# Preparation and first state-space chunk reordered in a two-layer sequence kernel

### What does this kernel compute?

```python
mod = t @ Wm + bm                     # t: (2, 512); Wm: (512, 3072)
shift_a, scale_a, gate_a, shift_ff, scale_ff, gate_ff = jnp.split(mod, 6, axis=-1)
y_mod = _ln(y) * (1 + scale_a[:, None]) + shift_a[:, None]      # y: (2, 2048, 512)
a_y = _s5(y_mod, Lam_re, Lam_im, B_re, B_im, C_re, C_im, D_diag, log_step)
y = y + gate_a[:, None] * a_y
cond = t @ Wc + bc
scale_c, shift_c = jnp.split(cond, 2, axis=-1)
y_norm = _ln(y) * (1 + scale_c[:, None]) + shift_c[:, None]
y_mod = y_norm * (1 + scale_ff[:, None]) + shift_ff[:, None]
h = jax.nn.gelu(y_mod @ W1 + b1)
y = y + gate_ff[:, None] * (h @ W2 + b2)
# layer 1: gamma = w @ Wg.T + bg, beta = w @ Wb.T + bb, w = t
# h = gamma * (ln(y) * ln_g + ln_b) + beta; q, k, v of h; 16 heads of full attention; projection; h1 = out + y
# result = gamma * (ln(h1) * ln_g + ln_b) + beta + h1

def _s5(u, ...):
    Lam_bar = jnp.exp(Lam * jnp.exp(log_step))
    B_bar = ((Lam_bar - 1.0) / Lam)[:, None] * Bc
    xs = scan(Lam_bar, einsum('bld,pd->blp', u, B_bar))
    return 2.0 * einsum('blp,dp->bld', xs, Cc).real + D_diag * u
```

### Which lines change?

The order of the loads, of the matmuls and of VectorE's list in the preparation is new. The waits on the eight state-space loads are split in three. The ten rows are made in three groups (0 to 3; 8 and 9; 4 to 7), TensorE adds each bias with one more matmul against the identity, and ScalarE writes the rows out with the 1 added where it is needed; GpSimd's ten additions go. Inside the preparation now lie: the moments and inverse roots of chunks 0 and 1, chunk 0's normalisation, turning, modulation and split, the load of chunk 2, the load of the gate rows, and the four products of C with the gate. The same pieces leave the second block. Tiles of the state-space layer are allocated earlier for that, and some take the place of preparation tiles.

```diff
+            for n in range(2):
+                load_wm(n)
             for n, name in enumerate(("B_re", "B_im")):
-                sp.dma_start(b_in[:, n, :], a["L0_cond_" + name]).then_inc(ld_ssm, 16)
-            for n, name in enumerate(("C_re", "C_im")):
-                sp.dma_start(c_in[:, n], a["L0_cond_" + name].rearrange("(k d) p -> d k p", d=P)).then_inc(ld_ssm, 16)
-            sp.dma_start(d_rows[:, :], a["L0_cond_D_diag"].rearrange("(k p) -> k p", p=P)).then_inc(ld_ssm, 16)
-            for n in range(6):
-                sp.dma_start(wm[n][:, :, :], a["L0_cond_Wm"].rearrange("(k p) n -> p k n", p=P)[:, :, n * D:(n + 1) * D]).then_inc(ld_wm[n // 2], 16)
+                sp.dma_start(b_in[:, n, :], a["L0_cond_" + name]).then_inc(ld_b, 16)
+            for n in range(2, 4):
+                load_wm(n)
             for b in range(B):
                 for at, n, name in ((0, 6, "L0_cond_bm"), (6, 2, "L0_cond_bc"), (8, 1, "L1_cond_bg"), (9, 1, "L1_cond_bb")):
                     sp.dma_start(mod[b:b + 1, at:at + n, :], rows(a[name], n)).then_inc(ld_row, 16)
                 for at, name in enumerate(("L1_cond_ln_g", "L1_cond_ln_b")):
                     sp.dma_start(ln_gb[b:b + 1, at:at + 1, :], rows(a[name], 1)).then_inc(ld_row, 16)
-            sp.dma_start(wc[:, :, :], a["L0_cond_Wc"].rearrange("(k p) n -> p k n", p=P)).then_inc(ld_wc, 16)
+            sp.dma_start(x[0][:, :, :], a["x"][0, 0:CH].rearrange("(t p) d -> p t d", p=P)).then_inc(ld_x[0], 16)
+            for n, name in enumerate(("C_re", "C_im")):
+                sp.dma_start(c_in[n], a["L0_cond_" + name].rearrange("(k d) p -> d k p", d=P)).then_inc(ld_cd, 16)
+            sp.dma_start(d_rows[:, :], a["L0_cond_D_diag"].rearrange("(k p) -> k p", p=P)).then_inc(ld_cd, 16)
+            sp.dma_start(x[1][:, :, :], a["x"][1, 0:CH].rearrange("(t p) d -> p t d", p=P)).then_inc(ld_x[1], 16)
             for n, name in enumerate(("Wg", "Wb")):
                 sp.dma_start(wgb[n][:, :, :], a["L1_cond_" + name].rearrange("(m p) k -> p m k", p=P)).then_inc(ld_wgb, 16)
+            for n in range(4, 6):
+                load_wm(n)
+            for n in range(2):
+                sp.dma_start(wc[n][:, :, :], a["L0_cond_Wc"].rearrange("(k p) n -> p k n", p=P)[:, :, n * D:(n + 1) * D]).then_inc(ld_wc, 16)
+
+            sp.wait_ge(rows_copied, 4)
+            sp.dma_start(vec_dram[V_GATE_A], vec[:, V_GATE_A, :]).then_inc(gate_stored, 16)
+            sp.wait_ge(gate_stored, 16)
             for b in range(B):
-                sp.dma_start(x[b][:, :, :], a["x"][b, 0:CH].rearrange("(t p) d -> p t d", p=P)).then_inc(ld_x, 16)
-
+                sp.dma_start(gate[b][:, :], vec_dram[V_GATE_A, b:b + 1, :].broadcast_to((P, D))).then_inc(gate_ld, 16)
+            sp.wait_ge(norm_ready, TT)
+            sp.dma_start(x[0][:, :, :], a["x"][0, CH:2 * CH].rearrange("(t p) d -> p t d", p=P)).then_inc(x_ld[0], 16)
             sp.wait_ge(vec_ready, 1)
-            sp.dma_start(vec_dram.rearrange("v b d -> b v d"), vec[:, :, :]).then_inc(vec_stored, 16)
-            sp.wait_ge(vec_stored, 16)
-            sp.wait_ge(ld_x, 16 * B)
+            sp.dma_start(vec_dram[0:V_GATE_A].rearrange("v b d -> b v d"), vec[:, 0:V_GATE_A, :]).then_inc(vec_stored, 16)
+            sp.dma_start(vec_dram[V_GATE_F], vec[:, V_GATE_F, :]).then_inc(vec_stored, 16)
+            sp.wait_ge(gate_ld, 16 * B)
+            sp.wait_ge(vec_stored, 32)
...
-            pool.wait_ge(ld_row, 16 * 6 * B)
-            for n in range(10):
-                pool.wait_ge(sec_copied, n + 1)
-                pool.tensor_tensor(mod[:, n, :], sec[:, n % 2, :], mod[:, n, :], ALU.add).then_inc(sec_added, 1)
+            for k in range(KT):
+                pool.wait_ge(u_ready, 2 * (k + 1))
+                pool.tensor_tensor(u_lo[:, k, :], u[k % 2][:, :], u_hi[:, k, :].bitcast(F32), ALU.subtract).then_inc(ulo_ready, 1)
...
+            def project(group):
+
+                for k in range(KT):
+                    for n in GROUPS[group]:
+                        w = wm[n] if n < 6 else (wc[n - 6] if n < 8 else wm[n - 8])
+                        pe.matmul(projection(group, n), cond_t[:, k, :], w[:, k, :], start=(k == 0), stop=False)
+                pe.wait_ge(ld_row, 16 * 6 * B)
+                for n in GROUPS[group]:
+                    mm = pe.matmul(projection(group, n), ident[0:B, 0:B], mod[:, n, :], start=False, stop=True)
+                mm.then_inc(sec_ready, 1)
+
+            def turn_vectors(vectors):
+
+                for v in vectors:
+                    for k in range(KT):
+                        at = COLS + (v * KT + k) * B
+                        mm = pe.transpose(psum[:, SMALL, at:at + B], vec[:, v, k * P:(k + 1) * P], ident[0:B, 0:B])
+                mm.then_inc(col_tp, 1)
...
+            pe.wait_ge(cond_ready, 1)
+            pe.wait_ge(ld_wm[0], 64)
+            project(0)
+
+            pe.wait_ge(bbar_ready, 1)
+            for part in range(2):
+                for k in range(KT):
+                    mm = pe.transpose(psum[:, BOTH + part, k * P:(k + 1) * P], b_bar[:, part, k * P:(k + 1) * P], ident[:, :])
+                mm.then_inc(b_tp, 1)
+            pe.wait_ge(ld_cd, 48)
+            pe.transpose(psum[:, SECOND, 0:KT], d_rows[:, :], ident[0:KT, 0:KT]).then_inc(d_tp, 1)
...
+                    mm = pe.transpose(psum[:, TURNED + n, k * P:(k + 1) * P], c_in[n][:, k, :], ident[:, :])
+                mm.then_inc(c_tp, 1)
+            pe.wait_ge(rows_copied, 3)
+            turn_vectors((V_GAIN_A, V_SHIFT_A, V_GATE_A))
+
+            pe.wait_ge(norm_ready, TT)
+            pe.wait_ge(c_copied, 2)
+            pe.wait_ge(ld_wgb, 32)
+            pe.wait_ge(b_hi, 2)
+            pe.wait_ge(b_lo, 2)
+            for j in range(2 * KT):
+                if j % 2 == 0:
+                    k = j // 2
+                    if k >= 2:
+                        pe.wait_ge(u_ready, 2 * (k - 1))
+                    for t in range(TT):
+                        mm = pe.transpose(psum[:, TURNED + k % 2, t * P:(t + 1) * P], norm[:, t, k * P:(k + 1) * P], ident[:, :])
+                    mm.then_inc(tr_ready, 1)
+                if j >= 2:
+                    pe.wait_ge(gb_ready, j - 1)
+                for m in range(KT):
+                    mm = pe.transpose(psum[:, BOTH + j % 2, m * P:(m + 1) * P],
+                                      wgb[j // KT][:, m, (j % KT) * P:(j % KT + 1) * P], ident[:, :])
+                mm.then_inc(gb_tp, 1)
+            pe.wait_ge(gb_ready, 2 * KT)
+            project(1)
+            pe.wait_ge(ld_wm[1], 32)
+            pe.wait_ge(ld_wc, 32)
+            pe.wait_ge(d_copied, 1)
+            project(2)
...
+            pe.wait_ge(col_ready, 2)
+            turn_vectors(range(V_GAIN_F, V_GATE_A))
...
+            def take_row(group, n, out, plus):
+
+                act.wait_ge(sec_ready, group + 1)
+                act.activation(out, projection(group, n), ACT.Identity, bias=plus).then_inc(rows_copied, 1)
...
+            take_row(0, 0, vec[:, V_SHIFT_A, :], 0.0)
+            take_row(0, 1, vec[:, V_GAIN_A, :], 1.0)
+            take_row(0, 2, vec[:, V_GATE_A, :], 0.0)
+            take_row(0, 3, mod[:, 3, :], 0.0)
+            for n in range(2):
+                act.wait_ge(b_tp, n + 1)
+                act.activation(s5["b_hi"][:, :, n * P:(n + 1) * P], psum[:, BOTH + n, :].rearrange("p (k s) -> p k s", s=P),
+                               ACT.Copy).then_inc(b_hi, 1)
+            take_root(0)
...
+                act.wait_ge(c_tp, n + 1)
+                act.activation(s5["c"][:, n, :], psum[:, TURNED + n, :], ACT.Copy, scale=times).then_inc(c_copied, 1)
+            act.wait_ge(inverse, INVERSE)
+            for t in range(TT):
+                act.activation(norm[:, t, :], x[0][:, t, :], ACT.Identity, scale=inv[:, t:t + 1], bias=off[:, t:t + 1]).then_inc(norm_ready, 1)
+            act.wait_ge(col_tp, 1)
+            take_columns(V_GAIN_A, V_SHIFT_A)
+            take_columns(V_GATE_A, V_GATE_A)
+            act.wait_ge(col_ready, 2)
+            act.wait_ge(c_copied, 2)
+            take_root(1)
+            gain, shift = columns[:, V_GAIN_A, :, 0], columns[:, V_SHIFT_A, :, 0]
             for j in range(2 * KT):
+                if j % 2 == 0:
+                    k = j // 2
+                    act.wait_ge(tr_ready, k + 1)
+                    if k >= 2:
+                        act.wait_ge(ulo_ready, k - 1)
+                    act.activation(u[k % 2][:, :], psum[:, TURNED + k % 2, :], ACT.Identity, scale=gain[:, k:k + 1], bias=shift[:, k:k + 1]).then_inc(u_ready, 1)
+                    act.activation(u_hi[:, k, :], psum[:, TURNED + k % 2, :], ACT.Identity, scale=gain[:, k:k + 1], bias=shift[:, k:k + 1]).then_inc(u_ready, 1)
                 act.wait_ge(gb_tp, j + 1)
-                act.activation(wm[j // KT][:, j % KT, :], psum[:, j % 4, :], ACT.Copy).then_inc(gb_ready, 1)
-            copy_projections(8, 10)
-            act.wait_ge(col_tp, 1)
```

(156 more changed lines are left out.)

41 lines of the change are left out of this document (8 added, 33 removed).

### Where does the old version spend its time?

The page is one execution under the profiler, slowest core; times in us unless marked ns, Lnnn a source line. Parts: engine busy times, 40 slices in busy tenths (PEclk is TensorE's granted clock), DMA queues, the critical chain, the costliest instruction groups (busy, mean ns, idle before and its releaser), DMA issues.

```text
span 2955.1 us, 40978 instructions
## 1 busy us (share of the span) xinstructions
PE 2852.5 (97%) x14818; PEld 1916.9 (65%) x14818; DVE 1988.9 (67%) x3534; ACT 1525.2 (52%) x2788; POOL 1814.4 (61%) x840
## 2 busy tenths in 40 slices
PE   4899999999999999999999999999999999999997
PEld 2787788888888887755555555555555555555456
DVE  7873332322323555768888888888888888888539
ACT  3552232332333321246676667666666667666744
POOL 2676310111100333238999899999899999999854
PEclk8899999999999999999999999999999999999999
DMA  6443100000001567486779887788877789777868
GB/s 217 164 147 123 58 15 15 29 29 29 29 0 62 184 214 220 173 201 137 165 155 192 189 183 158 163 177 192 190 154 165 168 194 190 170 150 163 188 194 300
DMA packets 158650, 431.84 MB, mean 146 GB/s; under 512 B 12501, under 2 KB 30905, under 8 KB 134742
## 3 DMA queue, kind: packets, MB, share of 16 engines
q0 software_dynamic: 26208, 190.85, 32.8%
q1 hardware_dynamic: 132248, 238.41, 25.2%
HBM read 144.51 MB, written 92.31 MB: 80 GB/s over the span
## 4 chain that ended last, share of the span: by engine, by line
DMA 22%; POOL 16%; PE 11%; issue 6%; DVE 1%; ACT 0%; POOLq 0%; DVEq 0%; SPq 0%; ACTq 0%
DMA pair<-pair 13%; POOL pair L2007 9%; DMA pair<-raw_weight 5%; DMA raw_weight<-pair 4%; PE psum L1759 3%; PE psum L1771 3%; PE psum L1744 2%; POOL raw_weight L2007 2%; POOL pair L2002 2%; POOL pair L1984 1%; POOL v_out L1970 1%; PE psum L37 1%; PE psum L39 1%; PE psum L38 1%; PE psum L1799 1%
## 5 line engine op out<-in xcount | busy, mean ns | idle before, releaser
L1890 DVE TENSOR_REDUCE part_max<-psum 128x1 f32<-128x512 f32 x1984 | 1211.7, 679 | 165.5 <-PE psum L1744 160.0
L1856 ACT ACTIVATE probs<-psum 128x512 f32<-128x512 f32 x2048 | 1042.3, 614 | 448.0 <-PE psum L1759 446.2
L1759 PE MATMUL psum<-queries,keys 128*128 128x512 f32 x2048 | 838.6, 412 | 7.8 <-PEq L2403 3.1
L2007 POOL TENSOR_TENSOR pair<-probs 128x2048 f32<-128x2048 f32 x163 | 767.8, 4717 | 85.4 <-ACT probs L1856 83.3
L1744 PE MATMUL psum<-keys,queries 128*128 128x512 f32 x1984 | 788.3, 398 | 0.5
L1759 PEld LDWEIGHTS psum<-queries,keys 128*128 128x128 f32 x2048 | 383.7, 188 | 342.7 <-issue 214.5
L1771 PE MATMUL psum<-probs,values 128*32 128x512 f32 x4096 | 507.0, 600 | 0.0
L1081 DVE TENSOR_TENSOR h_lo<-w_stage,h_hi 128x512 fp32r<-128x512 f32 x128 | 101.0, 790 | 484.3 <-ACT h_hi L989 484.2
L1744 PEld LDWEIGHTS psum<-keys,queries 128*128 128x128 f32 x1984 | 373.6, 188 | 76.2 <-DVE part_max L1890 23.8
L982 ACT ACTIVATE w_stage<-psum,b_col 128x512 f32<-128x512 f32 x128 | 88.3, 690 | 481.7 <-PE psum L39 480.9
L1771 PEld LDWEIGHTS psum<-probs,values 128*32 128x32 f32 x4096 | 107.1, 109 | 241.7 <-ACT probs L1856 125.7
(11 more groups left out here) (346 smaller groups left out, 4075.1 us busy)
## 6 DMA issues: line engine op xcount, KB each, us to landing
pair<-pair POOLq DMA_DIRECT2D x113, 1024.0 KB, 8.1
pair<-raw_weight POOLq DMA_DIRECT2D x35, 1024.0 KB, 8.1
raw_weight<-pair POOLq DMA_DIRECT2D x34, 1024.0 KB, 7.9
queries<-q_parts SPq DMA_DIRECT2D x96, 256.0 KB, 4.0
keys<-k_parts SPq DMA_DIRECT2D x42, 512.0 KB, 7.9
s_x<-in_x_dram SPq DMA_DIRECT2D x8, 1024.0 KB, 8.1
s_y<-in_x_dram SPq DMA_DIRECT2D x8, 1024.0 KB, 5.4
y_rows<-s_y SPq DMA_DIRECT2D x8, 1024.0 KB, 4.7
```

The costliest lines, as they stand in the source:

```text
L1759: nc.tensor.matmul(psum[:, SC + unit % 3, :], keys[place(count)[0]][:, h, kt * P:(kt + 1) * P], queries[count % NQ][:, h, :], start=True, ...
L1856: act.activation(probs[tile % NPROB][:, h, :], psum[:, SC + unit % 3, :], ACT.Exp).then_inc(exp_ready, 1)
L1890: dve.tensor_reduce(part_max[:, h * TT + qt, kc:kc + 1], max_slot(), AX.X, ALU.max).then_inc(max_read, 1)
L2007: pool.tensor_tensor(target[:, :, :], even[:, :, :], odd[:, :, :], ALU.add).then_inc(pair_ready, 1)
```

### What were the times without the change?

| what | before |
| --- | --- |
| time, median of 3 | 2956.81 us (2954.97 to 2958.14) |
| the profiled execution: its time | 2956.91 us |
| its span in the profile | 2955.1 us |
| TensorE busy in the span | 2852.5 us (97%) |
| TensorE busy in 0:20, 20:40, 40:60 us | 2.8, 13.6, 10.3 us |
| TensorE busy in 60:80, 80:100, 100:120 us | 11.2, 10.1, 18.6 us |
| granted TensorE clock in the same six stretches | 1.00, 0.91, 0.70, 0.62, 0.74, 0.91 |
| VectorE busy in the same six stretches | 9.2, 14.7, 15.4, 18.9, 18.9, 15.6 us |
| bytes moved by DMA in 0:20, 20:40, 40:60 us | 297, 385, 6 GB/s |

### What happened to the run time?

The edit hardly moved the run time (-0.24%).

The changed kernel takes 2949.72 us (median of 9 runs, 2945.98 to 2951.40) where the kernel before takes 2956.88 us in the same runs (2952.54 to 2958.41). The ratio is 0.9976, with an interval from 0.9966 to 0.9985: 7.2 us less. The profiled execution took 2951.4 us, its span is 2949.5 us.

The account below looks back on a forecast made before the run. VectorE's list was taken to bound the opening, with the part from 120 us on unchanged. -11.9 + 1.5 = -10.4 us gave 2946.4, raised to 2947 us for interlocking chains; 8 times in 10 between 2942 and 2953.

Parts of the forecast that it names:

- VectorE's list sets the pace of the opening: Opening, where TensorE waits: VectorE's list fills most of the preparation and the second block's opening up to chunk 0's rotation.
- 11.9 us leave the second block: Second block: moments and inverses of chunks 0 and 1 (8.3 us) and gating C (3.6 us) leave; first rotation 11.9 us sooner.
- The preparation gives back 4 + 3.7 + 4.2 us and pays 1.5, so the second block starts 1.5 us later: Preparation: earlier start 4, idle filled 3.7, vectors halved 4.2, new root wait 1.5; with 11.9 us taken on, 1.5 us later.
- VectorE's first operation: Start of the preparation: VectorE's list starts on the eigenvalue loads alone, not at 9.07 us; estimated gain 4 us.
- The vectors: VectorE in the preparation: the vectors' 8.4 us, from 47.98 to 56.41, halve, giving back 4.2 us.
- The new wait for ScalarE's root: VectorE in the preparation: a new wait on ScalarE's root costs some 1.5 us.
- GpSimd's additions left and its splits came: Preparation: GpSimd's additions go, but four full-width splits come in their place; no gain counted.
- near 58: End of VectorE's list in the preparation: last vector ready near 58 us in place of 56.4.
- near 61.6: End of the preparation block: near 61.6 us in place of 60.1.
- TensorE's and ScalarE's own chain: Preparation: chunk 0, the turned `Wg` and `Wb`, then six rows; ends at about the same time as VectorE's list.
- From 120 us on the change leaves that part alone: From 120 us on: TensorE is nearly always busy and the change leaves that part alone; only the opening can move.
- The predicted -10.4 us: Whole kernel: -11.9 us in the second block plus 1.5 us in the preparation, near 2946.4 us.

Follow-up runs that it names:

- the kernel at 20: The kernel before with ten extra unused transposes on TensorE early in its preparation: 2959.18 us (11 runs), ratio 1.0011 (1.0003 to 1.0020).

### Why was the prediction right in the time and wrong in one step?

**The main cause.** The opening gains 14.8 us and the feed-forward loop gives about 6 back. Moving the moments, the inverse roots, chunk 0's normalising, turning and splitting and the gating of C into the preparation lets VectorE rotate the first chunk's projection at 70.79 us and not at 85.57, while the second block starts at 60.2 us as before. The change also puts 41 more instructions into TensorE's code ahead of the feed-forward loop, and at that position TensorE stands still for about 2 us after each of the loop's two jumps back. With ten more unused transposes, which move the loop on by 20 instructions, the changed kernel took 2942.8 us and not 2949.7, and the stalls were gone. With 41 unused instructions put into the kernel before, that one took 2964.6 us beside 2957.2, with the stalls; with 61 it took 2955.9 and had none. The loss at the two jumps in the changed kernel's trace is 6.2 us: the stalls, and 1.7 us from a stretch of lower clock behind the first one. 14.8 - 6.2 = 8.6 us is expected, 7.2 was measured, and the interval of the ratio is 4.4 to 10.1 us.

**"VectorE's list sets the pace of the opening": right, except at one place in the preparation.** With VectorE's first operation 7.8 us later, the second block started 7.05 us later, and the median was 4.5 us higher. The exception is the wait for ScalarE's first root, which comes only after TensorE has made the first four rows and ScalarE has written them out. It was 3.3 us in the changed kernel's trace, 4.1 us with the ten transposes more and 4.8 us with the gating put back, and in these two VectorE's list ran 0.8 and 1.5 us late from there on.

**"11.9 us leave the second block": right in kind, 3 us short.** From the block's start to the first rotation it is 10.6 us, and it was 25.4: 14.8 less. The predicted 11.9 are the moments and inverses of chunks 0 and 1 and the gating of C alone. The rest is that GpSimd's splits of chunk 0 left too: the eight matrices of D now take 1.66 us in place of 3.72, and the two small products ahead of them 0.23 in place of 1.39, together 3.2 us. The Trainium skill, "SBUF — State Buffer", section "SBUF: two separate sides", has GpSimd and certain VectorE operations take turns at one pair of ports for whole instructions; these two durations agree with that, as do the two pairs of gating products before, 1.28 us ahead of GpSimd's first split and 2.35 us beside it; no run here isolates the port.

**"The preparation gives back 4 + 3.7 + 4.2 us and pays 1.5, so the second block starts 1.5 us later": it started 0.1 us later, with misses in both directions.** VectorE's first operation came 4.9 us sooner, not 4. The vectors took 2.1 us twice instead of 8.4, as forecast. The new wait for ScalarE's root was 3.3 us, not 1.5, as ScalarE first had four rows to write out (from 23.30 us, when TensorE had them ready), the high part of B and a table load of 1.28 us. GpSimd's additions left and its splits came, and the tables took 15.9 us where they had taken 15.7: no gain, as forecast. The gating in the preparation took 2.5 us and not the 3.6 of the second block. The last vector was ready at 57.4 us and not near 58, and the storing of the vectors and the end of the block took 2.8 us behind it and not 3.7, which the prediction had left as it was. So the block started at 60.2 us and not near 61.6. With the gating alone put back into the second block, VectorE idled 2.0 of its 2.5 us in the preparation, and the first rotation came 2.4 us later after the block's start. That TensorE's and ScalarE's own chain would end at about the same time as VectorE's list was right: the last row was written at 54.8 us, and VectorE came to it at 55.3.

**"From 120 us on the change leaves that part alone": the step that failed.** The operations there are the same, but their code stands elsewhere. One pass of the loop is 1678 instructions of TensorE. Where the later passes transferred nothing, 103 transfers brought 26,340 different instructions (30,373 in the trace less two repeated passes of this loop and one, of 677, of a later loop): 256 to a 16 KB piece. A pass is then 6.6 pieces and touches seven or eight, according to where it begins. With seven, no code was transferred in the later passes (103 transfers in the run). With eight, each pass fetched again, nine transfers in each (120 or 121 in the run). The jumps back show it as well: each took 3.3 to 3.9 us where the passes fetched again and 0.2 us in the two kernels where they didn't. Fetching again alone cost nothing: the kernel before does it, with 2957.2 us beside 2955.9 without (a ratio of 1.0000), as matmuls issued ahead of the branch cover the jump. It costs about 2 us a jump where the next piece is wanted within a few instructions of the jump's target: there, the third matmul waited. The Trainium skill, "Runtime: NRT & Kernel Launch", section "Instruction fetch mechanics", says that code comes in 16 KiB blocks and that "Branching breaks sequential prefetch"; the 16 KB transfers agree, and so do the six kernels whose jumps took over 3 us; in the other two the loop's code stayed at hand, and the jump took 0.2 us. The exact place of the border is inferred from where the stall appears and vanishes (at 41 instructions on from the kernel before it is there, at 0, 20 and 61 it is not, though the kernel at 20 had a median 2.8 us up that its trace doesn't explain); no trace shows the addresses.

The predicted -10.4 us thus missed a gain of 3.2 + 1.4 us less 0.2 that the list doesn't explain, and a loss of 6.2; the near hit, 2947 for 2949.7, is in part luck. The opening alone, at 14.8 us, would have given 2942, the edge of the forecast range. Not explained by either is a further step of 5.1 us near 1990 us in this one profiled execution, 3.4 us of waiting for a transfer between attention's buffers and a stretch of lower clock beside it. One of the three other profiled executions with the new preparation has a like one there, two have none, and two with the old preparation have one of 2 to 4 us near 2380 us; why it comes is open. The medians fit without it: 2956.3 - 14.8, and 0.9 for a preparation that ended later in the trace with the ten transposes, is 2942.4, and 2942.8 was measured.

### What carries over to other kernels?

When a block's opening is set by one engine's list, count how long that engine needs to the first operation on which the others hang, and look for the same engine's idle time and for late starts in the stage ahead; work moved there costs nothing as far as these reach. After any edit that changes an engine's instruction count ahead of a loop, look for idle time with no releaser just behind the loop's jump back, and compare the number of code transfers: a few unused instructions ahead of the loop can be worth as much as the edit (here 7.0 us beside 7.2). Instructions are to be counted in the trace, not in the source, since one product can be four of them.

### What did the hardware show that was not expected?

- Ten unused transposes made a kernel 7.0 us faster (2949.7 to 2942.8 us), and 41 unused instructions made another 7.5 us slower (2957.2 to 2964.6), by moving the loop's code alone.
- About seven 16 KB pieces of TensorE's code (1678 instructions, by the count of 256 to a piece) stay at hand over the jump back: no transfer for 386 us (399 to 785 us), two further passes of the loop.
- The same jump back takes TensorE's sequencer 0.2 us where the loop's code stays at hand and 3.3 to 3.9 us where it is fetched again, and the longer one alone leaves no idle time.
- A stall of 2 us can cost more than itself: after the first one the clock fell to its lower level for 3.4 us in the changed kernel, in the one with VectorE late and in the kernel before with 41 more, 1.7 us more in each; after others (both jumps with the gating put back, the second jump everywhere) it didn't fall.
